# Query weights that carry the attention scale, and count tables finished in place by one VectorE operation each in the first layer norm

## The chip, the cores and the metric

One NeuronCore of a Trainium2 chip runs the whole program. The metric is the time of one execution on the device in microseconds (us). Engines are named TensorE (PE in the profile, its weight loads PEld), VectorE (DVE), ScalarE (ACT), GpSimd (POOL) and SyncE (SP); SPq and ACTq are the queues on which SP and ACT issue DMAs.

## The reference

A graph of 1250 nodes with 512 features and 21250 edges (self loops among them) passes through four transformer layers, then through one weighted aggregation:

```python
for i in range(4):
    y = cond_layer_norm(x, cond, s1[i], b1[i])          # scale and shift from a condition per node
    q = (y @ wq[i] + bq[i]).reshape(N, 4, 128) * 128 ** -0.5
    k = (y @ wk[i] + bk[i]).reshape(N, 4, 128);  v = (y @ wv[i] + bv[i]).reshape(N, 4, 128)
    scores = einsum('ehd,ehd->eh', q[src], k[dst])
    attn = softmax of scores over the edges of each src
    x = x + segment_sum(attn[:, :, None] * v[dst], src).reshape(N, 512) @ wo[i] + bo[i]
    y = cond_layer_norm(x, cond, s2[i], b2[i])
    x = x + relu(y @ m_w1[i] + m_b1[i]) @ m_w2[i] + m_b2[i]
x1 = layernorm(x0 + x)
out = layernorm(x1 + segment_sum(edge_weight * x1[src], dst) @ W.T)
```

Several edges may join the same two nodes. The softmax over edges equals a dense softmax over all 1250 x 1250 pairs if the logarithm of each pair's edge count is added to its score, with a very large negative number where there is no edge.

## The kernel before

**Tables.** The first 185 us turn the edge list into two dense tables of ten tiles of 128 x 1250 each, in SBUF: `CW[:, 0]` holds edge counts, `CW[:, 1]` summed edge weights. TensorE multiplies one-hot matrices, VectorE adds the sums into the tables (L1084 to L1092). Before that the tables are filled with zeros; seven tiles of the weight half are filled by DMA from an eighth (`ZERO_BY_DMA`, L400), and behind these two small fills of `stacks` go out on the same queue (L402, L404). VectorE's first addition waits for all nine (`zero_dma`, L1066). The semaphore `tables_done` (L1160) ends the stage.

**From counts to what the mask adds.** ScalarE takes `Ln(2 * count + 2^-60)` of each count tile in place (`log_counts`, L814, in the order `L_ORDER`), SP stores it to the DRAM tensor `l_table` (L492). When all ten are stored (`l_stored`, L496), SP loads the first four into the four buffers `Lr` (L498), then issues `load_bo(0)` (L449), then the layer's `load_stacks` (L440, L442: semaphore `stacks2_in`). In layer 0, head 0, VectorE finishes each tile in its `Lr` buffer with `count_table` (L1163 to L1168): `scalar_tensor_tensor` takes `min(2e27 * log, log)`, which leaves the logarithm of a real count as it is and drives that of no edge far down, and `tensor_scalar` subtracts ln 2 and divides by `SCALE`. SP stores the result to `l_table` and loads the next tile into the buffer (L510, L514). From head 1 on ScalarE's queue reloads `Lr` from `l_table` (L853, in `exp`).

**One layer.** Layer norm row tiles 0 to 9 go through VectorE (`center`, `norm`), TensorE (`turn_y`), ScalarE (`y_hi_`) and VectorE again (`y_lo_`): every operand of a product is held as a rounded part and a residue ("hi" and "lo"), and a product takes three matmuls (`mm3`, L1498). Between the tiles TensorE runs the jobs of `JOBS_AT`: values of tile t (`v0` to `v7`, later `v8` and `v9`) and the five query-key blocks of head 0 (`qk0` to `qk4`). For each job ScalarE rounds from PSUM (`v_hi_`, `qk_hi_`) and VectorE makes the residue (`v_lo_` at L1236, `qk_lo_` at L1228). Then `pe.wait_ge(stacks2_in, ...)` and `wait("qk_split", GROUPS)` (L1818, L1819) stand in front of `scores_a(0, 0, 0)`. For each of 40 pairs of head and row tile, TensorE makes scores, VectorE's `mask` (L1249) adds `Lr`, multiplies by `-SCALE` and takes the row's minimum, ScalarE's `exp` follows, and the transposed result is multiplied with the values. The MLP follows with the same pattern.

**Order of work.** Each engine runs one program written out by hand; the order in it is the order of issue, and semaphores tie the engines together. GpSimd makes the residues of the weights: `first_rest` for the first six pieces of layer 0 (behind `tables_done`), `rest` for all others, and adds `bo_rows` to x (`add_bo`, L650).

**Memory.** `Lr` is allocated where `CW` begins; `q_hi`, `q_lo`, `k_hi`, `k_lo`, `bo_rows` and the `wo` parts lie over count tiles 4 to 9, and `yT` and others over the weight tiles. So `qk_hi_` in layer 0 waits for the stores of the tiles it overwrites (`QK_STORES`), `y_hi_` for those of the weight tables (`w_stored`).

Of the kernel before, what the change touches and what calls it, by code (L numbers as in the profile page):

```python
# [17 lines left out]
ALU = mybir.AluOpType  # L18
# [120 lines left out]
def build(nc, T, out):  # L139
    ctx = ExitStack()  # L140
    with ctx:
# [57 lines left out]
        Lr = sb("Lr", [P, LBUFS, NP], F32)  # L199
# [103 lines left out]
        tables_done, log_made, log_fell, l_made = (sem(n) for n in ("tables_done", "log_made", "log_fell", "l_made"))  # L303
# [3 lines left out]
        l_out = [sem(f"l_out{i}") for i in range(LBUFS)]  # L307
# [80 lines left out]
        def _(sp):  # L388
# [10 lines left out]
            for t in ZERO_BY_DMA:  # L399
                sp.dma_start(CW[:, 1, t, :], CW[:, 1, ZERO_SOURCE, :]).then_inc(zero_dma, 16)  # L400
# [4 lines left out]
                         zeros[SLOTS * C16:STACK, 0:(KINDS - 1 - S2) * D].rearrange("p (k d) -> p k d", d=D)).then_inc(zero_dma, 16)  # L405
            sp.wait_ge(ones_set, 1)
# [83 lines left out]
            for n, t in enumerate(L_ORDER):  # L490
                sp.wait_ge(log_made, n + 1)
                sp.dma_start(l_dram[t], CW[:, 0, t, :]).then_inc(l_stored[L_STORE[n]], 16)  # L492
                if n in (1, 2):
                    store_weights(n + 2)
            for i, count in enumerate(L_STORES):
                sp.wait_ge(l_stored[i], 16 * count)  # L496
            for i in range(LBUFS):
                sp.dma_start(Lr[:, i, 0:N], l_dram[i]).then_inc(l_in[i], 16)  # L498
            load_bo(0)

            def layer(l, ahead):
# [4 lines left out]
                if l == 0:  # L506
                    for i in range(NT + 1):
                        if i < NT:
                            sp.wait_ge(l_made, i + 1)
                            sp.dma_start(l_dram[i], Lr[:, i % LBUFS, 0:N]).then_inc(l_out[i % LBUFS], 16)  # L510
                        if i:
                            sp.wait_ge(l_out[(i - 1) % LBUFS], 16 * ((i - 1) // LBUFS + 1))
                            sp.wait_ge(S["masked"], START + i)
                            sp.dma_start(Lr[:, (i - 1) % LBUFS, 0:N], l_dram[(i + 3) % NT]).then_inc(l_in[(i - 1) % LBUFS], 16)  # L514
                        if i == 4:
                            load_piece(l, AHEAD_PIECES + 2)
# [4 lines left out]
                for n in range(AHEAD_PIECES + 2 + (l == 0), PER["piece_split"]):  # L521
# [32 lines left out]
        def _(pool):  # L554
# [73 lines left out]
            def layer(l, ahead):  # L628
# [45 lines left out]
                if l == 0:  # L674
                    pool.wait_ge(log_made, NT)
# [51 lines left out]
        def _(act):  # L727
# [88 lines left out]
            def layer(l, ahead):  # L816
# [28 lines left out]
                def exp(i):  # L845
# [40 lines left out]
                def piece_hi(n, after=0):  # L886
# [10 lines left out]
                    act.activation(hi, raw, ACT.Copy).then_inc(S["piece_hi"], 1)  # L897
# [67 lines left out]
            for n in range(2):  # L965
# [4 lines left out]
                act.activation(y_tile(n)[0], bank(5 + n % 2).rearrange("p (k c) -> p k c", k=KT), ACT.Copy).then_inc(S["y_hi"], 1)  # L970
            for l in range(LAYERS):
# [25 lines left out]
        def _(dve):  # L997
# [206 lines left out]
            def layer(l, ahead):  # L1204
# [34 lines left out]
                def mask(i):  # L1239
# [4 lines left out]
                    if l == 0 and i < NT:  # L1244
                        dve.wait_ge(l_made, i + 1)
# [3 lines left out]
                    dve.tensor_tensor_reduce(prob[:, i % 3, 0:N], ps[:, off:off + N], Lr[:, i % LBUFS, 0:N], -SCALE, BIG,  # L1249
# [724 lines left out]
```

## Time and profile before

| what | value |
|---|---|
| median of 3 runs | 1889.81 us (1889.56 to 1890.45) |
| the profiled execution's own time | 1889.3 us |
| its span | 1886.0 us, 30946 instructions |
| PE busy | 1758.1 us (93%) |
| DVE busy | 1274.2 us (68%) |
| ACT busy | 904.3 us (48%) |
| POOL busy | 407.9 us (22%) |
| chain that ended last, by engine | PE 76%, DVE 13%, issue 5%, ACT 2%, DMA 1% |

The span is what the profiler saw of one execution; the time holds some 3.3 us around it. Busy is the sum of an engine's instructions, with the share of the span. The chain goes back from the last instruction, at each step to what released it.

### The profile page before, as it was taken

How to read it: one execution, taken by the hardware profiler on the slowest of the kernel's cores; microseconds unless marked ns; L12 is line 12 of the kernel's file. 1: busy time of each engine (PE TensorE's matmuls, PEld its weight loads, DVE VectorE, ACT ScalarE, POOL GpSimd, SP SyncE). 2: the span in 40 equal slices, each digit the busy share in tenths (PEclk: the TensorE clock that was granted, in tenths of full speed). 3: DMA queues.
4: the chain of work that ended last, by engine and by line, in shares of the span. 5: the costliest groups of instructions: out<-in, count | busy, mean ns of one | idle time of the engine just before them, and what ended most of it. 6: DMA issues, size and time to landing. Idle time of an engine off the chain costs nothing.

```text
span 1886.0 us, 30946 instructions
## 1 busy us (share of the span) xinstructions
PE 1758.1 (93%) x11841; PEld 1505.9 (80%) x11841; DVE 1274.2 (68%) x2424; ACT 904.3 (48%) x1464; POOL 407.9 (22%) x525
## 2 busy tenths in 40 slices
PE   4765988999999999999999999999999999999898
PEld 3664767888888888888888888887878888888777
DVE  8999676755866466667755766767556567585744
ACT  9886443544543345455523544545325445453221
POOL 3223220000173200000652000004721000036201
PEclk9899999999999999999999999999999999999899
DMA  3040943422320133223210422422104223241121
GB/s 124 2 129 22 354 156 118 153 91 77 129 68 23 58 106 126 88 94 115 84 33 19 145 93 81 134 88 94 34 16 132 88 94 126 88 131 63 41 81 70
DMA packets 65903, 177.59 MB, mean 94 GB/s; under 512 B 6182, under 2 KB 24475, under 8 KB 65752
## 3 DMA queue, kind: packets, MB, share of 16 engines
q10 hardware_dynamic: 21600, 96.01, 15.2%
q1 hardware_dynamic: 44156, 79.61, 12.9%
q8 instruction: 95, 1.56, 0.3%
q14 instruction: 52, 0.42, 0.1%
HBM read 147.60 MB, written 23.39 MB: 91 GB/s over the span
## 4 chain that ended last, share of the span: by engine, by line
PE 76%; DVE 13%; issue 5%; ACT 2%; DMA 1%; DVEq 1%; SPq 1%; POOL 1%; POOLq 0%; ACTq 0%
PE ps L1498 66%; PE ps L1718 8%; DVE prob L1249 2%; DVE onehot L1053 2%; PE ps L1638 2%; DVE PT_lo L1265 1%; DVE CW L1086 1%; DVE CW L1088 1%; DVE CW L1084 1%; DVE CW L1092 1%; DVE Lr L1166 1%; ACT PT_hi L866 1%; DMA piece<-in_L_gnn_m_w_dram 1%; PE ps L1934 1%; DVEq L1076 1%
## 5 line engine op out<-in xcount | busy, mean ns | idle before, releaser
L866 ACT ACTIVATE PT_hi<-ps 128x512 fp32r<-128x512 f32 x400 | 238.6, 597 | 244.7 <-PE ps L1718 244.0
L1265 DVE TENSOR_TENSOR PT_lo<-ps,PT_hi 128x512 fp32r<-128x512 f32 x400 | 273.8, 686 | 49.0 <-ACT PT_hi L866 41.3
L848 ACT ACTIVATE prob<-prob,nmax 128x1250 f32<-128x1250 f32 x160 | 214.0, 1337 | 151.6 <-DVE nmax L1249 151.6
L1718 PE MATMUL ps<-ident,prob 128*128 128x128 f32 x1600 | 248.3, 278 | 13.3 <-DVE PT_lo L1265 12.9
L1249 DVE CUSTOM_DVE_ANT_0 prob<-ps,Lr 128x1250 f32<-128x1250 f32 x160 | 232.3, 1452 | 33.0 <-PE ps L1498 31.4
L1718 PEld LDWEIGHTS ps<-ident,prob 128*128 128x128 f32 x1600 | 181.6, 140 | 80.6 <-DVE PT_lo L1265 60.1
L1498 PE MATMUL ps<-PT_hi,v_hi 128*128 128x256 f32 x800 | 228.4, 285 | 6.2 <-DVE PT_lo L1265 6.2
L1498 PE MATMUL ps<-PT_lo,v_hi 128*128 128x256 f32 x800 | 226.1, 283 | 0.0
L1498 PE MATMUL ps<-PT_hi,v_lo 128*128 128x256 f32 x800 | 225.9, 282 | 0.0
L1498 PE MATMUL ps<-yT,wqk_hi 128*128 128x512 f32 (+1 forms) x768 | 213.0, 364 | 1.9 <-DVE k_lo L1228 1.9
L1498 PE MATMUL ps<-k_hi,q_hi 128*128 128x512 f32 (+2 forms) x480 | 192.3, 401 | 0.6
L1498 PE MATMUL ps<-k_hi,q_lo 128*128 128x512 f32 (+2 forms) x480 | 170.2, 355 | 0.0
L1498 PE MATMUL ps<-k_lo,q_hi 128*128 128x512 f32 (+2 forms) x480 | 169.9, 354 | 0.0
L1498 PE MATMUL ps<-win,onehot 128*128 128x112 bf16 x1680 | 99.3, 222 | 66.8 <-DVE CW L1092 58.9
L1498 PEld LDWEIGHTS ps<-PT_hi,v_hi 128*128 128x128 f32 x800 | 152.7, 191 | 8.2 <-DVE PT_lo L1265 5.7
L646 POOL TENSOR_TENSOR wo_lo<-piece,wo_hi 128x512 fp32r<-128x512 f32 x16 | 20.4, 1276 | 635.1 <-ACT wo_hi L897 635.1
L1498 PEld LDWEIGHTS ps<-PT_lo,v_hi 128*128 128x128 f32 x800 | 152.8, 191 | 0.1
L1498 PEld LDWEIGHTS ps<-PT_hi,v_lo 128*128 128x128 f32 x800 | 152.7, 191 | 0.0
L1498 PEld LDWEIGHTS ps<-win,onehot 128*128 128x128 bf16 x1680 | 91.7, 103 | 74.5 <-issue 68.3
L1279 DVE SCALAR_TENSOR_TENSOR x<-ps,rnorm,x 128x512 f32<-128x512 f32 x160 | 119.3, 745 | 44.8 <-PE ps L1498 44.7
L1498 PEld LDWEIGHTS ps<-yT,wqk_hi 128*128 128x128 f32 x768 | 132.0, 189 | 21.2 <-issue 2.3
L1498 PE MATMUL ps<-yT,wqk_lo 128*128 128x512 f32 (+1 forms) x384 | 137.1, 357 | 0.0
(200 smaller groups left out, 3709.1 us busy)
## 6 DMA issues: line engine op xcount, KB each, us to landing
Lr<-l_table ACTq DMA_DIRECT2D x150, 625.0 KB, 3.8
Lr<-l_table SPq DMA_DIRECT2D x14, 625.0 KB, 5.0
piece<-in_L_gnn_m_w_dram SPq DMA_DIRECT2D x32, 256.0 KB, 2.7
w_table<-CW SPq DMA_DIRECT2D x5, 1250.0 KB, 12.1
l_table<-CW SPq DMA_DIRECT2D x10, 625.0 KB, 11.7
l_table<-Lr SPq DMA_DIRECT2D x10, 625.0 KB, 3.8
prob<-w_table SPq DMA_DIRECT2D x10, 625.0 KB, 3.9
x<-in_x_dram SPq DMA_DIRECT2D x2, 2304.0 KB
```

Source lines behind the costliest of these rows:

```text
L646: pool.tensor_tensor(lo, raw, hi.bitcast(F32), ALU.subtract).then_inc(S["piece_split"], 1)
L848: act.activation(buf, buf, ACT.Exp, bias=nmax[:, i % 4:i % 4 + 1], scale=-1.0, accum_out=rsum[:, i % 4:i % 4 + 1]).then_inc(S["exped"], 1)
L866: act.activation(o, i, ACT.Copy).then_inc(S["pt_hi"], 1)
L1053: m = dve.tensor_scalar(onehot[:, j % SBUFS, b, :], iota_h[:], eT[:, 0, b, group], None, ALU.is_equal)
L1076: base = dve.value_load(grow_i[0:1, bass.ds(i * UNROLL_G + j, 1)], min_val=0, max_val=N - WIN)
L1084: dve.tensor_tensor(weights, weights, sums[:, 1], ALU.add).then_inc(e_chain, 1)
L1249: dve.tensor_tensor_reduce(prob[:, i % 3, 0:N], ps[:, off:off + N], Lr[:, i % LBUFS, 0:N], -SCALE, BIG, ALU.add, ALU.min, nmax[:, i % 4:i ...
L1265: dve.tensor_tensor(lo, i, hi.bitcast(F32), ALU.subtract).then_inc(S["pt_split"], 1)
L1279: dve.scalar_tensor_tensor(out=x[:, t, :], in0=bank(wo_bank(h, t)), scalar=rnorm[:, i % 8:i % 8 + 1], in1=x[:, t, :], op0=ALU.mult, op1=AL ...
L1498: return pe.matmul(o, a, b, start=start, stop=stop)
L1638: m = pe.transpose(bank(5 + n % 2, k * P, (k + 1) * P), y[:, k * P:(k + 1) * P], ident[:])
L1718: m = pe.transpose(bank(5 + n % 2, at * P, (at + 1) * P), prob[:, (NT * h + 2 * g + j) % 3, d * P:(d + 1) * P], ident[:])
```

## The change

The scale moves into the query side: query weights are multiplied by `SCALE` as ScalarE rounds them and, for the residue, on GpSimd by one more operation per query piece; the query bias is scaled as it is copied. The mask then adds the plain logarithm and multiplies by -1. The constant ln 2 is left out of the table, since a softmax doesn't see it. What remains per table is one `scalar_tensor_tensor`, here called a fall. It is done on the count tile itself, ahead of the store, in the course of layer 0's first layer norm at the places of `FALLS_AT`. `Lr` now has the pitch of the count tiles, so the buffers 0 to 3 are the count tiles 0 to 3, and the first four masks read them where they lie. The loads and second stores of SP are gone; ScalarE's queue loads the tiles from 4 on in head 0 too. The small zero fills of `stacks` go out ahead of the seven large ones.

```diff
-L_ORDER = (4, 5, 6, 7, 8, 0, 1, 2, 3, 9)
-L_STORE = (0, 0, 1, 1, 2, 3, 3, 3, 3, 3)
-L_STORES = (2, 2, 1, 5)
+L_ORDER = (4, 5, 6, 7, 8, 9, 0, 1, 2, 3)
+L_STORE = (0, 0, 1, 1, 2, 2, 3, 4, 5, 6)
+L_STORES = (2, 2, 2, 1, 1, 1, 1)
-ACT_L_AT = {1: (4,), 2: (5,), 3: (6,), 4: (7, 8), 5: (9,)}
+ACT_L_AT = {1: (6,), 2: (7,), 3: (8,), 4: (9,)}
+FALLS_AT = {"v0": (1, 2, 3), "qk2": (4,), "v5": (5,), "qk3": (6,), "qk4": (7, 8), "v7": (9,)}
...
-        Lr = sb("Lr", [P, LBUFS, NP], F32)
+        Lr = sb("Lr", [P, LBUFS, N], F32)
+        after_l = sb("after_l", [P, LBUFS * (NP - N)], F32)
...
+        def fallen(t):
+            return Lr[:, t, :] if t < LBUFS else CW[:, 0, t, :]
+
+        def is_query(n):
+            return QKO <= n < MLP1 and (n - QKO) % 3 == 0
...
-            for t in ZERO_BY_DMA:
-                sp.dma_start(CW[:, 1, t, :], CW[:, 1, ZERO_SOURCE, :]).then_inc(zero_dma, 16)
             zeros = CW[:, 1, ZERO_SOURCE, :].bitcast(BF16)
...
+            for t in ZERO_BY_DMA:
+                sp.dma_start(CW[:, 1, t, :], CW[:, 1, ZERO_SOURCE, :]).then_inc(zero_dma, 16)
...
+            for s in l_in:
+                sp.sem_inc(s, 16)
...
             for n, t in enumerate(L_ORDER):
-                sp.wait_ge(log_made, n + 1)
-                sp.dma_start(l_dram[t], CW[:, 0, t, :]).then_inc(l_stored[L_STORE[n]], 16)
+                sp.wait_ge(log_fell, n + 1)
+                sp.dma_start(l_dram[t], fallen(t)).then_inc(l_stored[L_STORE[n]], 16)
                 if n in (1, 2):
                     store_weights(n + 2)
             for i, count in enumerate(L_STORES):
                 sp.wait_ge(l_stored[i], 16 * count)
-            for i in range(LBUFS):
-                sp.dma_start(Lr[:, i, 0:N], l_dram[i]).then_inc(l_in[i], 16)
             load_bo(0)
...
-                if l == 0:
-                    for i in range(NT + 1):
-                        if i < NT:
-                            sp.wait_ge(l_made, i + 1)
-                            sp.dma_start(l_dram[i], Lr[:, i % LBUFS, 0:N]).then_inc(l_out[i % LBUFS], 16)
...
+                    if is_query(n):
+                        link(pool.tensor_scalar(raw, raw, SCALE, None, ALU.mult))
                     pool.tensor_tensor(lo, raw, hi.bitcast(F32), ALU.subtract).then_inc(S["piece_split"], 1)
...
-                if l == 0:
-                    pool.wait_ge(log_made, NT)
...
-                    if l == 0 and i < NT:
-                        return
                     wait("masked", i + 1)
-                    act.dma_start(Lr[:, i % LBUFS, 0:N], l_dram[(i + LBUFS) % NT]).then_inc(l_in[i % LBUFS], 16)
+                    if l == 0 and i < LBUFS:
+                        act.wait_ge(l_stored[3 + i], 16)
+                    act.dma_start(Lr[:, i % LBUFS, :], l_dram[(i + LBUFS) % NT]).then_inc(l_in[i % LBUFS], 16)
...
-                    act.activation(hi, raw, ACT.Copy).then_inc(S["piece_hi"], 1)
+                    act.activation(hi, raw, ACT.Copy, scale=SCALE if is_query(n) else 1.0).then_inc(S["piece_hi"], 1)
...
+            for i in (4, 5):
+                log_counts(i)
             for l in range(LAYERS):
                 layer(l, l < LAYERS - 1)
...
-            def count_table(i):
-                buf = Lr[:, i % LBUFS, 0:N]
-                dve.wait_ge(l_in[i % LBUFS], 16 * (i // LBUFS + 1))
-                dve.scalar_tensor_tensor(out=buf, in0=buf, scalar=FALL, in1=buf, op0=ALU.mult, op1=ALU.min).then_inc(log_fell, 1)
-                dve.wait_ge(log_fell, i + 1)
-                dve.tensor_scalar(buf, buf, LN2, 1.0 / SCALE, ALU.subtract, ALU.mult).then_inc(l_made, 1)
+            def fall(n):
+                logs = CW[:, 0, L_ORDER[n], :]
+                dve.wait_ge(log_made, n + 1)
+                dve.scalar_tensor_tensor(out=fallen(L_ORDER[n]), in0=logs, scalar=FALL, in1=logs, op0=ALU.mult, op1=ALU.min).then_inc(log_fell, 1)
...
-                    dve.tensor_tensor_reduce(prob[:, i % 3, 0:N], ps[:, off:off + N], Lr[:, i % LBUFS, 0:N], -SCALE, BIG,
+                    dve.tensor_tensor_reduce(prob[:, i % 3, 0:N], ps[:, off:off + N], Lr[:, i % LBUFS, :], -1.0, BIG,
...
                 def job_lo(name):
+                    if l == 0:
+                        for n in FALLS_AT.get(name, ()):
+                            fall(n)
...
                     center(step)
+                    if l == 0 and step == 2:
+                        fall(0)
                     y_lo_(step - 2)
                     norm(step)
```

The ten calls of `count_table` in VectorE's layer 0 (two ahead of the jobs of tile 9, one behind `mask(0)`, one behind `v_lo_(9)`, six in the groups of head 0) are removed, as is the rest of SP's loop of layer 0.

## Rows read from the trace of the kernel before

**Rows 1.** VectorE's timeline, layer 0: start us, us, operation [idle before <-releaser]

```profile
197.06 0.69 DVE L1236 TENSOR_TENSOR v_lo<-ps,v_hi 128x512 fp32r<-128x512 f32 x1 [3.18 <-ACT v_hi L843]
...
199.07 0.69 DVE L1200 TENSOR_TENSOR yT<-ps,yT 128x512 fp32r<-128x512 f32 x1 [0.66 <-ACT yT L825]
...
241.34 1.46 DVE L1249 CUSTOM_DVE_ANT_0 prob<-ps,Lr 128x1250 f32<-128x1250 f32 x1 [0.59 <-PE ps L1498]
...
309.83 0.75 DVE L1228 SCALAR_TENSOR_TENSOR q_lo<-ps,bias,q_hi 128x512 fp32r<-128x512 f32 x1 [2.20 <-ACT q_hi L835]
```

**Rows 2.** VectorE's timeline, the same moments of layer 1, and `v_lo(6)`

```profile
599.64 0.69 DVE L1236 TENSOR_TENSOR v_lo<-ps,v_hi 128x512 fp32r<-128x512 f32 x1 [3.07 <-ACT v_hi L843]
...
634.68 0.69 DVE L1236 TENSOR_TENSOR v_lo<-ps,v_hi 128x512 fp32r<-128x512 f32 x1 [2.14 <-ACT v_hi L843]
...
641.80 1.46 DVE L1249 CUSTOM_DVE_ANT_0 prob<-ps,Lr 128x1250 f32<-128x1250 f32 x1 [0.57 <-PE ps L1498]
...
696.97 0.75 DVE L1228 SCALAR_TENSOR_TENSOR q_lo<-ps,bias,q_hi 128x512 fp32r<-128x512 f32 x1 [2.20 <-ACT q_hi L835]
```

**Rows 3.** The two lines of `count_table`: durations in ns, min/median/max

```profile
L1166 DVE SCALAR_TENSOR_TENSOR Lr<-Lr x10: 1448/1451/2207, 227.0 to 299.7; 128x1250 f32<-128x1250 f32 x10
L1168 DVE TENSOR_SCALAR Lr<-Lr x10: 810/812/1773, 228.5 to 301.2; 128x1250 f32<-128x1250 f32 x10
```

**Rows 4.** TensorE's timeline, layer 0: values of tile 2, first matmul of the scores

```profile
200.76 0.58 PE L1498 MATMUL ps<-wv_hi,yT 128*128 128x512 f32 x1
...
239.22 0.39 PE L1498 MATMUL ps<-k_hi,q_hi 128*128 128x512 f32 x1
```

**Rows 5.** GpSimd's timeline, layer 0

```profile
185.35 4.97 POOL L588 TENSOR_TENSOR wv_lo<-wv_raw,wv_hi 128x512 fp32r<-128x512 f32 x4 [9.00 <-DVE viol L1160]
190.28 2.52 POOL L588 TENSOR_TENSOR wqk_lo<-wqk_raw,wqk_hi 128x512 fp32r<-128x512 f32 x2
...
230.20 13.41 POOL L650 TENSOR_TENSOR x<-x,bo_rows 128x512 f32<-128x512 f32 x10 [4.19 <-DMA bo_rows<-in_L_gnn_bo_dram]
```

**Rows 6.** VectorE's timeline: two operations of `count_table` beside GpSimd's additions

```profile
230.72 1.77 DVE L1168 TENSOR_SCALAR Lr<-Lr 128x1250 f32<-128x1250 f32 x1
...
242.72 2.21 DVE L1166 SCALAR_TENSOR_TENSOR Lr<-Lr 128x1250 f32<-128x1250 f32 x1
```

**Rows 7.** Timeline of SP's queue behind the last store of a logarithm

```profile
222.10 0.44 SPq L449 DMA_DIRECT2D bo_rows<-in_L_gnn_bo_dram  x1
222.59 0.57 SPq L440 DMA_DIRECT2D stacks_sb<-w_stack  x1
223.20 0.50 SPq L442 DMA_DIRECT2D stacks_sb<-b_stack  x1
```

**Rows 8.** The second stores of the tables (L510): issue to landing

```profile
DMA to landing us min/median/max: 3.0/3.8/5.4
```

**Rows 9.** DMA issues by line: count, KB each, median us to landing

```profile
l_table<-CW SPq DMA_DIRECT2D x10, 625.0 KB, 11.7
...
piece<-in_L_gnn_wo_dram SPq DMA_DIRECT2D x16, 256.0 KB, 2.6
...
bo_rows<-in_L_gnn_bo_dram SPq DMA_DIRECT2D x4, 256.0 KB, 3.2
```

**Rows 10.** TensorE's timeline, table stage, behind a long wait

```profile
49.13 2.96 PE L1498 MATMUL ps<-win,onehot 128*128 128x112 bf16 x30 [7.68 <-DVE CW L1092]
```

**Rows 11.** Stretches: busy us per engine (instructions), then PEclk, DMA share, GB/s

```profile
49.00:56.00 7.00, 6.71 (x79) 6.44 (x80) 6.06 (x15) 5.49 (x5) 2.41 (x3) 0.57 0.01 2
...
168.00:175.00 7.00, 5.41 (x77) 5.09 (x78) 6.73 (x16) 3.16 (x3) 5.48 (x12) 0.78 0.00 0
...
195.00:200.00 5.00, 5.00 (x25) 3.69 (x25) 2.28 (x4) 2.43 (x3) 0.00 (x0) 1.00 1.02 406
...
236.00:242.00 6.00, 6.00 (x31) 4.99 (x30) 2.23 (x4) 2.73 (x4) 6.00 (x6) 1.00 0.01 3
```

**Rows 12.** Waits before 30 us: who for whom, us in total, times, longest

```profile
DVE CW L1084 <- DMA stacks_sb<-CW: 1.8, 1, 1.8
```

More of the change, by code:

```diff
@@ L12 @@
-import math
 from contextlib import ExitStack
@@ L302, in build @@
         g_chain, g_onehot, g_sum = (sem(n) for n in ("g_chain", "g_onehot", "g_sum"))
-        tables_done, log_made, log_fell, l_made = (sem(n) for n in ("tables_done", "log_made", "log_fell", "l_made"))
+        tables_done, log_made, log_fell = (sem(n) for n in ("tables_done", "log_made", "log_fell"))
         w_stored = [sem(f"w_stored{i}") for i in range(len(W_PARTS))]
@@ L306, in build @@
         l_stored = [sem(f"l_stored{i}") for i in range(len(L_STORES))]
-        l_out = [sem(f"l_out{i}") for i in range(LBUFS)]
         l_in = [sem(f"l_in{i}") for i in range(LBUFS)]
@@ L520, in layer @@
                 load_b2(l)
-                for n in range(AHEAD_PIECES + 2 + (l == 0), PER["piece_split"]):
+                for n in range(AHEAD_PIECES + 2, PER["piece_split"]):
                     load_piece(l, n)
@@ L587, in first_rest @@
                 _, hi, lo = piece_parts(n)
+                if is_query(n):
+                    link(pool.tensor_scalar(first_raw(n), first_raw(n), SCALE, None, ALU.mult))
                 pool.tensor_tensor(lo, first_raw(n), hi.bitcast(F32), ALU.subtract).then_inc(S["piece_split"], 1)
@@ L645, in rest @@
                     raw, hi, lo = piece_parts(n)
+                    if is_query(n):
+                        link(pool.tensor_scalar(raw, raw, SCALE, None, ALU.mult))
                     pool.tensor_tensor(lo, raw, hi.bitcast(F32), ALU.subtract).then_inc(S["piece_split"], 1)
@@ L745, in biases @@
                 act.wait_ge(bias_turned, 1)
-                act.activation(bias_all[:].rearrange("p k l t -> p (k l t)"), bank(7, 0, BIAS_ROWS), ACT.Copy)\
-                   .then_inc(bias_copied, 1)
+                of_all = bias_all[:].rearrange("p k l t -> p (k l t)")
+                act.activation(of_all[:, 0:LAYERS * KT], bank(7, 0, LAYERS * KT), ACT.Copy, scale=SCALE)
+                act.activation(of_all[:, LAYERS * KT:BIAS_ROWS], bank(7, LAYERS * KT, BIAS_ROWS), ACT.Copy).then_inc(bias_copied, 1)
             def row_hi(i):
@@ L758, in first_hi @@
                 _, hi, _ = piece_parts(n)
-                act.activation(hi, first_raw(n), ACT.Copy).then_inc(S["piece_hi"], 1)
+                act.activation(hi, first_raw(n), ACT.Copy, scale=SCALE if is_query(n) else 1.0).then_inc(S["piece_hi"], 1)
             def sines():
@@ L1243, in mask @@
                         wait("turned", 5 * g + (5 if j else 3))
-                    if l == 0 and i < NT:
-                        dve.wait_ge(l_made, i + 1)
+                    if l == 0 and i < LBUFS:
+                        dve.wait_ge(log_fell, NT - LBUFS + i + 1)
                     dve.wait_ge(l_in[i % LBUFS], l * (16 * H * NT // LBUFS) + 16 * (i // LBUFS + 1))
@@ L1306, in layer @@
                         stats(NT - 1)
-                if l == 0:
-                    for i in range(2):
-                        count_table(i)
                 for name in JOBS_AT[NT - 1]:
@@ L1312, in layer @@
                 mask(0)
-                if l == 0:
-                    count_table(2)
                 recip(0)
@@ L1318, in layer @@
                 v_lo_(9)
-                if l == 0:
-                    count_table(3)
                 for h in range(H):
@@ L1351, in layer @@
                                 mask(i)
-                            if l == 0 and h == 0 and r in (2, 4) and 4 <= i + 1 + r // 4 < NT:
-                                count_table(i + 1 + r // 4)
                         if not last:
```

7 lines of the change are left out of this document (removed).

## The prediction

> **What bounds the kernel now.** I read the page first: TensorE is busy for nearly all of the span except its first eighth, so a change to VectorE's tables can pay only where TensorE waits for VectorE. Then the chain that ended last, cut to 180 to 330 us: in layer 0 it leaves TensorE for the two lines of `count_table` again and again, in no other layer. Last the VectorE timeline of layer 0 and, as a control, of layer 1, which runs the same program without count tables. The reader is to compare three moments in each: the first value residue `v_lo(0)`, the first `mask`, and the first `q_lo` of head 1 [rows 1, 2]. From `v_lo(0)` to `mask(0)` layer 0 takes 241.34 - 197.06 = 44.28 us, layer 1 641.80 - 599.64 = 42.16; from `mask(0)` to head 1's `q_lo` 68.49 against 55.17. So the tables cost 2.12 + 13.32 = 15.4 us of path. Their own work is 10 x (1.45 + 0.81) = 22.6 us [rows 3]; 7 of it lies beside other work.
>
> **What the change removes.** All ten pairs at these places, and with them ten stores and fourteen loads of the SP queue. If nothing replaced them, layer 0 would run as layer 1: **-15.4**. If the masks' tables had been free all along, nothing would be gained; the chain, which runs through both lines of `count_table`, excludes that.
>
> **What it adds on VectorE: ten single operations ("falls").** An operation of this kind took 1.45 us at the median [rows 3]. I place them by the timeline of layer 1, moved back by 599.64 - 197.06 = 402.58 us.
> Fall 0 stands between `center(2)` and `y_lo(0)`, where VectorE waits for ScalarE and, through it, for the landing of the first weight table, longer than a fall takes: hidden. Falls 4 and 5 stand ahead of `qk_lo(0,2)` and `v_lo(5)`, where VectorE again waits for ScalarE, and that for TensorE, longer than a fall takes: hidden. Fall 6 takes the first count table's old place and ends before `k_hi` of job 3 is there: hidden. Falls 7 and 8 stand between `v_lo(6)` and `qk_lo(0,4)`: they end at most 0.3 us late for it, while TensorE is in the values of tile 7. Falls 1 to 3 stand ahead of `v_lo(0)`: 3 x 1.4 = 4.2 us (each starts a little before the one ahead has drained) in an idle of 3.18, with 0.66 more ahead of `y_lo(2)` [rows 1], and TensorE takes up the values of tile 2 at 200.76, 1 us after that residue's end at 199.76 [rows 4]: hidden by themselves.
>
> Falls 0 to 3 meet GpSimd, though. GpSimd runs six weight residues from 185.35 to 192.80 [rows 5], and the change adds a scaling operation to the fifth (its price is not in the trace; I take 1.0, and 1.28, a residue's time [rows 5], bounds it above). Two operations of the old tables that met GpSimd's ten additions of `bo_rows` took 1.77 instead of 0.81 and 2.21 instead of 1.45 [rows 6]: they waited for the end of the GpSimd instruction in progress. Fall 0 meets the third residue 0.2 us before its end. It holds up the fourth, so the six and the scaling end near 196.8, fall 1 (from 193.85) waits 0.3 us and fall 2 a whole residue, 1.25. VectorE then starts `v_lo(0)` at 193.85 + 4.2 + 1.55 = 199.6, 2.5 us late, and ends `y_lo(2)` at 201.5; TensorE stands **+0.8**. From below the term is 0 (no meeting), from above 3 (three whole residues, 3.8 us, in place of 1.55).
> The Trainium skill, SBUF — State Buffer, section Who interferes with whom, calls this an exclusive lock: a VectorE instruction with two SBUF inputs and a GpSimd instruction that reads SBUF block each other for a whole instruction, whichever was issued first. It speaks against moving the falls here: with the worst order of issue it would make the sum 1887.7 instead of 1885.5; the two meetings in this trace agree with it.
>
> **What it moves: the end of the SP queue's stores.** This is the term that decides. Before, all ten tables were stored right behind their logarithms, and after waiting for all of them SP issued `load_bo(0)` at 222.10 and the two loads of `stacks2_in` at 222.59 and 223.20 [rows 7]. TensorE waits for `stacks2_in` in front of the first scores of layer 0, and arrived 16 us later, at 239.22 [rows 4]. Now each store waits for its fall, SP still waits for all stores before `load_bo(0)`, and fall 9 is the last but one thing VectorE does before the scores:
> `v_lo(6)` ends at 634.68 + 0.69 - 402.58 = 232.8 [rows 2]; falls 7 and 8 end at 235.6, the two small residues of `qk_lo(0,4)` at 236.4, fall 9 at 237.8. A store of a table from SBUF landed after 3.0 to 5.4 us, median 3.8 [rows 8]: 241.6. SP then needs 0.5 us for `load_bo` and 0.6 for the first stack load [rows 7], so the loads go out at 242.1 and 242.7. Their own landing is not shown; the nearest rows are a weight piece (2.6) and the row broadcast (3.2) [rows 9]. I take 2.6, as the first is of like size and pattern: 244.7 to 245.3, say 244.9. TensorE would have been there at 239.22 - 2.12 = 237.1. **+7.8** (6.8 to 9.6).
>
> **What the stall costs beyond itself.** After TensorE had stood for 7.68 us, its next 30 one-hot matmuls took 2.96 us [rows 10], and the granted clock was 0.57 over the 7 us from there (the level of 1.2 GHz for most of it); over the 7 us from another pause's end at 168 it was 0.78 [rows 11]. That is 7 x 0.43 = 3.0 and 7 x 0.22 = 1.5 us of lost clock. Before the change TensorE comes to the scores without a pause. **+2.2** (1.5 to 3).
>
> **Late next.** `load_bo` lands about 245 instead of before 230.2, so the ten additions on GpSimd (13.41 us [rows 5]) end near 258.5. The first consumer, `add_wo(0,0)`, comes some 20 us after `mask(0)`, near 268; the first weight residue of `wo`, 13 us after it, near 261: both hidden. The additions now lie beside the first two `recip`s, whose second operation has two SBUF inputs: **+0.3** (0 to 1.3).
>
> **At no cost.** Scaling in ScalarE's copies is the same instruction with another constant. GpSimd's 16 scalings cost at most 1.28 us each, in an engine that is busy for 22% of the span and waits for ScalarE ahead of nearly every weight residue; uncovered, each would cost that. The two logarithms moved ahead lie in ScalarE's wait for TensorE before `v_hi(0)`. The bias copy becomes two short ones, ahead of one-hots that VectorE is late for. In the later layers table loads, masks and buffers run as before. The zero fills: VectorE's first addition waited 1.8 us for the last small fill [rows 12]; the same bytes now end with a large one, so -0.5 to +0.5, and I take 0.
> The stores of weight tables 3 and 4 now follow falls 1 and 2, 5 to 6 us later. The DMA engines are busy at 1.02 until 200 us [rows 11] with what was issued ahead of them, so their place in the line stays: 0.
>
> **Sum.** -15.4 + 7.8 + 2.2 + 0.8 + 0.3 = -4.3 us. The profiled execution took 1889.3 us (span 1886.0 and 3.3 around it), which gives 1885.0; the median of the runs is 0.5 above the profiled one, so **1885.5**. All low ends give -15.4 + 6.8 + 1.5 - 0.5 = -7.6, all high ends -15.4 + 9.6 + 3 + 3 + 1.3 + 0.5 = +2.0; as not all fall together, this case's own range is 1882 to 1889.
>
> **Rivals.**
> No stall: the stacks are in before TensorE comes, because the last falls run earlier than I place them or the small loads land at once. For it speaks only that the loads had 16 us to spare; against it, that the order on SP is fixed and the last store alone takes 3 us. Time: 1889.8 - 15.4 + 0.8 + 0.3 = 1875.5.
> The store of the last table lands late: one place, SP's wait for `l_stored`. The stores behind the logarithms landed after 11.7 us [rows 9], because they queued behind one another and behind the weight tables. With 11.7 for 3.8 the stall grows by 7.9 and the time is 1893.4, slower than before. It turns slower from a landing of 8.1 us on, and by 0.2% from 11.9. Against it: from 236 to 242 us the DMA engines moved next to nothing [rows 11], and of the new falls only three stores come in the ten microseconds before.
> The weight-table stores lose their place: were the DMA line empty at 195 us, parts 3 and 4 would land some 5.5 us later, `y_hi(4)` would hold up ScalarE, and TensorE would stand up to 5 us: 1890.5, no change.
>
> **How the numbers follow.** The stall as worked out 0.76, no stall 0.10, late store 0.05, lost place 0.09. A difference of 0.2% (3.8 us, about what a measurement of this kernel can tell from none) lies at 1886.0 and 1893.6. Of the first case some 0.46 lies below 1886.0 and 0.30 above; with "no stall" faster has 0.56; same takes 0.30, the lost place and part of the late store: 0.40; slower 0.04. The range of 1880 to 1889.5 leaves out "no stall" and both late cases' upper ends.
>
> **What would show it.** TensorE idle of 7 to 9 us right before the first scores of layer 0, ended by the DMA of `stacks_sb`; a granted clock near half in the microseconds after; from `mask(0)` to head 1's `q_lo` about 55 to 58 us; falls 1 to 3 between `norm(3)` and `v_lo(0)`, at least one over 2 us; the additions of `bo_rows` starting near 245. I am wrong if TensorE reaches the scores after the stacks, if the falls hold up `y_lo(2)` by more than 3 us, or if the loop over edge groups before 185 us changes its length.

## The result and the profile after

The changed kernel took 1884.02 us (median of 7 runs, 1883.37 to 1885.82) against 1889.81 us of the kernel before (7 runs, 1886.95 to 1892.3): ratio 0.9973, 95% interval 0.9962 to 0.9984, faster by a little more than what can be told from no change. The profiled execution took 1885.5 us, its span 1883.7.

One cut of layer 0 serves for every run below: the end of the tables (VectorE's write of `viol`), TensorE's first matmul of the scores, `mask(0)`, head 1's first `q_lo`, the end.

| kernel | tables end | tables to scores | of it wait before the scores | scores to mask(0) | mask(0) to q_lo | q_lo to end |
|---|---|---|---|---|---|---|
| before | 185.21 | 54.01 | 0 | 2.12 | 68.49 | 1576.17 |
| after | 186.71 | 60.77 | 7.88 | 3.78 | 56.18 | 1576.26 |
| stacks_before_wait | 184.79 | 57.86 | 4.93 | 3.77 | 55.93 | 1575.35 |
| stacks_early | 186.26 | 52.80 | 0 | 2.11 | 56.37 | 1575.16 |
| old_fill_order | 186.28 | 61.32 | 8.42 | 3.77 | 56.07 | 1576.06 |
| scale_only | 185.06 | 56.35 | 0 | 2.11 | 67.84 | 1576.24 |
| pool_gate | 185.85 | 52.02 | 0 | 2.11 | 56.15 | 1576.47 |
| gate_bo | 185.92 | 52.86 | 0 | 2.11 | 56.54 | 1576.77 |
| gate_bo_spread | 185.63 | 54.63 | 0 | 2.11 | 55.97 | 1576.26 |
| bo_short | 185.88 | 52.74 | 0 | 2.12 | 55.26 | 1576.30 |
| falls_short | 186.79 | 51.92 | 0 | 2.11 | 56.14 | 1576.54 |
| gate_old_fill | 186.14 | 51.03 | 0 | 2.11 | 56.16 | 1576.26 |

From the end of the tables to head 1, after less before is: -1.12 us until TensorE is ready for the scores, +7.88 of waiting, +1.66 on the scores, -12.31 in head 0, together -3.89. In the profile the tables themselves ended 1.50 us later, which makes the spans differ by 2.3 us only. The tables' end lay between 184.79 and 186.79 us over these twelve executions, so a difference of 1.5 us can't be put down to the change; nor can one of 1.6 us behind head 1's `q_lo`, where all twelve run the same work but for the scalings.

VectorE's timeline of the kernel after (start us, us, operation, and in brackets the idle time ahead and who ended it) answers to [rows 1] (L1165 is the fall, L1233 `v_lo`, L1197 `y_lo`, L1246 the mask, L1254 `recip`'s second operation, L1225 `q_lo`):

```profile
195.29 5.89 DVE L1165 SCALAR_TENSOR_TENSOR CW<-CW 128x1250 f32<-128x1250 f32 x3
201.10 0.68 DVE L1233 TENSOR_TENSOR v_lo<-ps,v_hi 128x512 fp32r<-128x512 f32 x1
...
202.36 0.68 DVE L1197 TENSOR_TENSOR yT<-ps,yT 128x512 fp32r<-128x512 f32 x1
...
235.03 2.82 DVE L1165 SCALAR_TENSOR_TENSOR Lr<-CW 128x1250 f32<-128x1250 f32 x2
...
238.56 1.45 DVE L1165 SCALAR_TENSOR_TENSOR Lr<-CW 128x1250 f32<-128x1250 f32 x1
...
251.26 1.46 DVE L1246 CUSTOM_DVE_ANT_0 prob<-ps,Lr 128x1250 f32<-128x1250 f32 x1 [10.30 <-PE ps L1491]
...
254.42 1.34 DVE L1254 SCALAR_TENSOR_TENSOR rnorm<-nmax,rinv 128x1 f32<-128x1 f32 x1
...
307.44 0.75 DVE L1225 SCALAR_TENSOR_TENSOR q_lo<-ps,bias,q_hi 128x512 fp32r<-128x512 f32 x1 [2.20 <-ACT q_hi L832]
```

Falls 1 to 3 take 5.89 us (2.06, 2.53 and 1.45 one by one) where three alone would take 4.2; fall 9 ends at 240.01; `mask(0)` comes 11 us later; the 254.42 row is an operation on one element per partition that takes 0.16 us elsewhere. Why `mask(0)` is late stands on SP's queue and on TensorE (same columns), to be read beside [rows 7] and [rows 4]:

```profile
230.89 9.46 SPq L499 DMA_DIRECT2D l_table<-Lr  x4
243.35 0.33 SPq L456 DMA_DIRECT2D bo_rows<-in_L_gnn_bo_dram  x1
243.74 0.58 SPq L447 DMA_DIRECT2D stacks_sb<-w_stack  x1
244.37 0.46 SPq L449 DMA_DIRECT2D stacks_sb<-b_stack  x1
```

```profile
247.48 0.80 PE L1491 MATMUL ps<-k_hi,q_hi 128*128 128x512 f32 x1 [7.88 <-DMA stacks_sb<-b_stack]
```

SP issues the last store behind fall 9 and takes up its next work at 243.35; the second stack load is issued at 244.37 and TensorE starts at 247.48, having been ready at 239.60. The clock then, in the view of stretches (columns as in [rows 11]), is at its lower level:

```profile
247.00:251.00 4.00, 3.52 (x11) 2.87 (x11) 0.00 (x0) 0.00 (x0) 4.00 (x4) 0.50 0.35 114
251.00:256.00 5.00, 4.98 (x23) 3.97 (x21) 3.21 (x5) 2.03 (x3) 5.00 (x5) 0.96 0.37 124
```

GpSimd, beside [rows 5], and TensorE's waits from 184 to 241 us (who for whom, us in total, times, longest):

```profile
186.85 6.20 POOL L584 TENSOR_TENSOR wv_lo<-wv_raw,wv_hi 128x512 fp32r<-128x512 f32 x4 [9.00 <-DVE viol L1159]
193.14 1.52 POOL L583 TENSOR_SCALAR wqk_raw<-wqk_raw 128x512 f32<-128x512 f32 x1
194.74 3.75 POOL L584 TENSOR_TENSOR wqk_lo<-wqk_raw,wqk_hi 128x512 fp32r<-128x512 f32 x2
...
247.00 12.47 POOL L648 TENSOR_TENSOR x<-x,bo_rows 128x512 f32<-128x512 f32 x10 [18.64 <-DMA bo_rows<-in_L_gnn_bo_dram]
```

```profile
PE ps L1491 <- POOL wv_lo L584: 1.1, 1, 1.1
...
PE ps L1491 <- DVE yT L1197: 0.4, 1, 0.4
```

The two waits say that GpSimd, held up by fall 0, made TensorE wait for a weight residue, and that `y_lo(2)` was late for it as well.

### The profile page after: what moved, and what is told of

It is laid out like the page before. It is cut to its first block, busy times and chain, and to the rows that moved or that the text cites. A ratio compares the mean times of both kernels' runs of the same rounds, so it can differ in the third digit from the quotient of the medians.

```text
span 1883.7 us, 30938 instructions
## 1 busy us (share of the span) xinstructions
PE 1761.6 (94%) x11841; PEld 1510.1 (80%) x11841; DVE 1268.0 (67%) x2414; ACT 904.1 (48%) x1465; POOL 432.6 (23%) x541
## 4 chain that ended last, share of the span: by engine, by line
PE 78%; DVE 12%; issue 4%; ACT 2%; DMA 1%; DVEq 1%; POOL 1%; SPq 1%; POOLq 0%; ACTq 0%
PE ps L1491 67%; PE ps L1711 9%; DVE onehot L1052 2%; PE ps L1631 2%; DVE prob L1246 1%; DVE PT_lo L1262 1%; DVE CW L1085 1%; DVE CW L1087 1%; DVE CW L1083 1%; DVE CW L1091 1%; ACT PT_hi L863 1%; DMA piece<-in_L_gnn_m_w_dram 1%; PE ps L1927 1%; DVEq L1075 0%; DMA CW<-CW 0%
## 5 line engine op out<-in xcount | busy, mean ns | idle before, releaser
L1246 DVE CUSTOM_DVE_ANT_0 prob<-ps,Lr 128x1250 f32<-128x1250 f32 x160 | 232.3, 1452 | 42.6 <-PE ps L1491 40.8
```

## The experiments

Four runs took up the wait, the fills and the scaling; six more, built on the best of these, the small terms.

**stacks_early.** One load leaves its place behind the stores.

```diff
             start_rows(0)
+            load_stacks(0, slice(S2, CKINDS, 2), slice(S2, CKINDS, 2), stacks2_in)
...
-                sp.wait_ge(S["m2_ready"], START + l * NT)
-                load_stacks(l, slice(S2, CKINDS, 2), slice(S2, CKINDS, 2), stacks2_in)
+                if l:
+                    sp.wait_ge(S["m2_ready"], START + l * NT)
+                    load_stacks(l, slice(S2, CKINDS, 2), slice(S2, CKINDS, 2), stacks2_in)
```

> The kernel after, with one load moved: layer 0's second half of the one-hot stacks (stacks2_in) is issued right behind the first half, before the weight pieces, and no longer behind SP's waits for the ten stores. Theory (the wait of 7.88 us in front of layer 0's first scores is SP's order of work, and the low granted clock of the 4 us after it is that wait's consequence): the idle before the scores falls below 1 us, the scores-to-mask(0) stretch goes from 3.78 us back to about 2.1, and the span shortens by 7.9 + 1.7 = 9.6 us: about 1874.5 us, ratio to the kernel before 0.992. Rival A (something else, such as the falls on VectorE or the keys' residues, would hold the scores just as long): no change against the kernel after, 1884. Rival B (the clock falls there whatever TensorE did before): the stall goes but the 1.7 us stay: 1876.

Measured: 1874.59 us (5 runs, 1873.92 to 1874.65), ratio to the kernel before 0.9924 (0.9911 to 0.9936). TensorE's row of the scores has no bracket any more, and `mask(0)` follows in 2.11 us:

```profile
239.06 0.39 PE L1493 MATMUL ps<-k_hi,q_hi 128*128 128x512 f32 x1
```

```profile
241.17 1.46 DVE L1248 CUSTOM_DVE_ANT_0 prob<-ps,Lr 128x1250 f32<-128x1250 f32 x1 [0.59 <-PE ps L1493]
...
252.37 0.84 DVE L1256 SCALAR_TENSOR_TENSOR rnorm<-nmax,rinv 128x1 f32<-128x1 f32 x1
```

The wait was SP's order of work and nothing else, and the clock fell because of the wait: both rivals are out. 9.4 us of the change's gain had been given back there.

**stacks_before_wait.** The same load right behind the last store's issue.

```diff
+            load_stacks(0, slice(S2, CKINDS, 2), slice(S2, CKINDS, 2), stacks2_in)
             for i, count in enumerate(L_STORES):
                 sp.wait_ge(l_stored[i], 16 * count)
             load_bo(0)
```

> The kernel after, with the same load issued right behind the last store and before SP's waits for all stores: a smaller dose of the same remedy. The store of fall 9's table is issued at about 240.0 us in the profile of the kernel after; the two loads then at about 240.5 and 241.1, 3.3 us earlier than now. Theory of the order on SP: the wait before the scores is 7.9 - 3.3 = 4.6 us (3.5 to 5.5), the time 1880 to 1881. If the landing and not the issue is what counts (the loads queue behind the store on the same DMA engines): the wait stays above 6.5 us and the time above 1882. Does the clock fall after a shorter wait too: if it does, scores to mask(0) takes over 3 us again; if not, 2.1.

Measured: 1881.14 us (5 runs, 1879.61 to 1883.10), ratio 0.9963 (0.9950 to 0.9976). The wait:

```profile
242.65 0.79 PE L1493 MATMUL ps<-k_hi,q_hi 128*128 128x512 f32 x1 [4.93 <-DMA stacks_sb<-b_stack]
```

It shrank by 2.95 us with the issue, as the order on SP would have it: counted from the end of fall 9 the second load went out 3.35 us earlier, and TensorE started 3.5 us behind it instead of 3.1. The clock's price did not shrink. Scores to `mask(0)` took 3.77 us behind 4.93 us of waiting, 3.78 behind 7.88, 3.77 behind 8.42 (old_fill_order, below) and 2.11 behind none. In all three the first block of scores ran at 0.50 throughout, so this number can't tell them apart; the clock rose only behind that block. The whole price is read at TensorE's second block of scores, here in stacks_early, stacks_before_wait, after and old_fill_order:

```profile
243.76 0.40 PE L1493 MATMUL ps<-k_hi,q_hi 128*128 128x512 f32 x1
...
249.67 0.40 PE L1493 MATMUL ps<-k_hi,q_hi 128*128 128x512 f32 x1
...
254.09 0.40 PE L1491 MATMUL ps<-k_hi,q_hi 128*128 128x512 f32 x1
...
253.94 0.40 PE L1491 MATMUL ps<-k_hi,q_hi 128*128 128x512 f32 x1
```

From the start of the first block that is 4.70 us without a wait, and 7.02, 6.61 and 6.34 behind waits of 4.93, 7.88 and 8.42: 2.32, 1.91 and 1.64 us lost, the most behind the shortest wait.

**old_fill_order.**

```diff
+            for t in ZERO_BY_DMA:
+                sp.dma_start(CW[:, 1, t, :], CW[:, 1, ZERO_SOURCE, :]).then_inc(zero_dma, 16)
             zeros = CW[:, 1, ZERO_SOURCE, :].bitcast(BF16)
...
-            for t in ZERO_BY_DMA:
-                sp.dma_start(CW[:, 1, t, :], CW[:, 1, ZERO_SOURCE, :]).then_inc(zero_dma, 16)
```

> The kernel after, with the zero fills back in the order of the kernel before (large ones first). In the profile VectorE's first addition of a one-hot came at 18.86 us before and at 19.41 us after. If the order of the fills is what delayed it: first addition near 18.9, and 0.5 us off the time, 1883.5 against 1884.0, which these rounds can hardly separate from none. If the 1.5 us by which the tables ended later in the profile of the kernel after come from the fills through a shifted clock: 1.5 us. If they vary from execution to execution: nothing, and the ends of the tables scatter by 1 to 2 us over the runs of one kernel.

Measured: 1884.59 us (11 runs, 1882.13 to 1885.80), ratio 0.9976 (0.9968 to 0.9985), no different from after. VectorE's first addition, first of the kernel after, then of this one:

```profile
19.41 0.45 DVE L1083 TENSOR_TENSOR CW<-CW,ps 128x280 f32 x1 [2.40 <-DMA CW<-CW]
```

```profile
18.93 0.45 DVE L1083 TENSOR_TENSOR CW<-CW,ps 128x280 f32 x1 [1.91 <-DMA stacks_sb<-CW]
```

The order of the fills costs 0.5 us at that addition, and the tables end at 186.28 us all the same: over the twelve executions their end is 185.7 on average in the four with the old order and 186.0 in the eight with the new, within the scatter of either.

**scale_only.** The kernel before with the first part of the change alone.

```diff
+                if is_query(n):
+                    link(pool.tensor_scalar(first_raw(n), first_raw(n), SCALE, None, ALU.mult))
                 pool.tensor_tensor(lo, first_raw(n), hi.bitcast(F32), ALU.subtract).then_inc(S["piece_split"], 1)
...
-                act.activation(hi, first_raw(n), ACT.Copy).then_inc(S["piece_hi"], 1)
+                act.activation(hi, first_raw(n), ACT.Copy, scale=SCALE if is_query(n) else 1.0).then_inc(S["piece_hi"], 1)
...
-                dve.tensor_scalar(buf, buf, LN2, 1.0 / SCALE, ALU.subtract, ALU.mult).then_inc(l_made, 1)
+                dve.tensor_scalar(buf, buf, LN2, 1.0, ALU.subtract, ALU.mult).then_inc(l_made, 1)
```

> The kernel before, with only the first part of the change: the query weights and biases carry the scale, the count tables are still made by two operations each at their old places (the second one now only subtracts ln 2; the masks multiply by -1). Theory: the scalings cost nothing, as ScalarE's copies are the same instructions and GpSimd's sixteen extra operations of about 1.5 us lie in an engine with slack: 1889.8, within 0.1% of the kernel before. Rival: fifteen of the sixteen scalings stand ahead of a residue that TensorE waits for in every head: up to 15 x 1.5 = 23 us slower, or, where only some are exposed, anything between; then the change itself would be worth more without them.

Measured: 1889.15 us (12 runs, 1886.96 to 1894.12), ratio 1.0001 (0.9993 to 1.0010): the sixteen scalings cost nothing that shows, and 1.9 us at most by the interval. Its stretch from the tables to the scores is 2.34 us longer than before's, with no wait of TensorE for GpSimd in it; over the first 14 us behind the tables' end the clock was 0.63 in it and 0.76 in before, and 1.5 us of the difference show in the first matmuls of job `qk4`, which come behind the same pause of 1.94 us in both kernels. Before, then scale_only:

```profile
233.30 0.47 PE L1498 MATMUL ps<-yT,wqk_hi 128*128 128x256 f32 x2 [1.94 <-DVE k_lo L1228]
```

```profile
233.97 0.62 PE L1506 MATMUL ps<-yT,wqk_hi 128*128 128x256 f32 x2 [1.94 <-DVE k_lo L1236]
```

The job's 24 matmuls up to the next job then take 2.95 us in the one and 4.46 in the other: the same pause, and the clock at either level.

**pool_gate** (on stacks_early, as all that follow).

```diff
             def first_rest(n):
+                if n == QKO:
+                    pool.wait_ge(log_fell, 4)
```

> The kernel stacks_early, and GpSimd holds back the scaling and the residues of its fifth and sixth weight pieces until falls 0 to 3 are done, so that falls 1 to 3 meet no GpSimd work. Theory (of the three falls' 5.96 us, 1.7 are waits for GpSimd instructions in progress): the three take 4.2 us, y_lo(2) ends 1.7 us earlier, TensorE's wait of 2.13 us for it shrinks to about 0.4, and the time falls by 1.7 us from 1874.6: 1872.9. Rival (the falls are that slow by themselves, or TensorE is bound elsewhere there): the three still take near 6 us, or they shorten and the scores start no earlier; 1874.6.

Measured: 1874.47 us (5 runs, 1874.10 to 1876.17), ratio 0.9920 (0.9907 to 0.9934). VectorE:

```profile
194.42 4.20 DVE L1169 SCALAR_TENSOR_TENSOR CW<-CW 128x1250 f32<-128x1250 f32 x3
198.53 0.68 DVE L1237 TENSOR_TENSOR v_lo<-ps,v_hi 128x512 fp32r<-128x512 f32 x1
```

4.20 us, as without a neighbour: the other 1.8 of stacks_early's 5.96 were waits for GpSimd. TensorE's wait for `y_lo(2)` is gone, yet the scores start only 0.78 us earlier, as TensorE was bound by its clock there: 0.50 in 190 to 195 us in this execution, 0.87 in that of stacks_early. No time can be told from this pair.

**gate_bo** (on pool_gate).

```diff
+                if n == 8:
+                    sp.wait_ge(l_stored[2], 16 * L_STORES[2])
+                    load_bo(0)
...
             for i, count in enumerate(L_STORES):
                 sp.wait_ge(l_stored[i], 16 * count)
-            load_bo(0)
```

> The kernel pool_gate, and load_bo(0) is issued when tables 8 and 9 are stored (bo_rows lies over table 8), ahead of the last table's store, instead of behind all stores. The rows then land near 241 us instead of 248, and GpSimd's ten additions run from 241 to 253.5 instead of 248 to 260.7. Theory (in stacks_early mask(0) to head 1's q_lo took 56.37 us against 55.17 of layer 1 because the additions hold up recip's second operations at 0.84, 0.72 and 0.37 us instead of 0.16 and, at their end, the residue wo_lo, for which TensorE waited 0.4 us): the wait for wo_lo goes, one or two of the three recips stay slow, 0.4 to 0.8 us gained, 1872.3. Rival (the 1.2 us have another cause): no change, 1872.9.

Measured: 1875.66 us (5 runs, 1875.05 to 1877.43), ratio 0.9927 (0.9913 to 0.9940): missed. The additions came 3.1 us earlier, and TensorE's wait for `wo_lo` went, but the two `recip`s that they met waited longer, and TensorE's waits for residues of VectorE behind them rose to 2.3 us from the 1.4 of pool_gate:

```profile
244.06 0.93 DVE L1260 SCALAR_TENSOR_TENSOR rnorm<-nmax,rinv 128x1 f32<-128x1 f32 x1
...
252.57 1.12 DVE L1260 SCALAR_TENSOR_TENSOR rnorm<-nmax,rinv 128x1 f32<-128x1 f32 x1
```

`mask(0)` to `q_lo` took 56.54 us, no less than the 56.15 of pool_gate.

**gate_bo_spread** (on gate_bo): `"v0": (1, 2), "v1": (3,)` in `FALLS_AT`.

> The kernel gate_bo with fall 3 moved from ahead of v_lo(0) to ahead of v_lo(1). Theory (two falls fit in VectorE's idle of 3.2 us ahead of v_lo(0); a third makes TensorE wait for y_lo(2)): that wait goes, but VectorE is busy without a break behind v_lo(1) too, so the next residue y_lo(4) is 1.4 us late instead, and table 7's store lands 4 us later, near the moment at which ScalarE needs its place for k_hi: between 0.4 us faster and 1 us slower than gate_bo. Rival (there is slack behind v_lo(1)): 0.4 us faster or more.

Measured: 1877.61 us (5 runs, 1875.36 to 1880.99), ratio 0.9939 (0.9925 to 0.9952), 2 us slower than gate_bo, for a reason that neither theory names: GpSimd's gate waits for fall 3 as well, so its residues began 3.1 us later, and TensorE's list of waits has a new line:

```profile
PE ps L1497 <- POOL wqk_lo L590: 2.4, 1, 2.4
```

What spreading the falls does by itself stays open.

**bo_short** (on stacks_early).

```diff
-                    pool.tensor_tensor(x[:, t, :], x[:, t, :], bo_rows[:], ALU.add).then_inc(S["bo_added"], 1)
+                    part = slice(0, D if l else 8)
+                    pool.tensor_tensor(x[:, t, part], x[:, t, part], bo_rows[:, part], ALU.add).then_inc(S["bo_added"], 1)
```

> The kernel stacks_early, but layer 0 adds only the first 8 of the 512 columns of bo_rows: the computation leaves out most of that addition, so that what GpSimd's ten additions cost beside head 0 can be read. Theory (they are the whole excess of layer 0 over layer 1 in that stretch): mask(0) to head 1's q_lo falls from 56.37 to 55.2 us, recip's second operation takes 0.16 us each time, and the time falls by 1.2 us to 1873.4. Rival (the loads of the count tables into Lr, which are new there in layer 0 alone, or the clock): it stays at 56.4, 1874.6.

Measured: `mask(0)` to `q_lo` 55.26 us against 56.37, and every `recip` short again; as time 1875.82 us (5 runs, 1873.79 to 1876.82), ratio 0.9925 (0.9911 to 0.9938), which doesn't show 1 us. By the stretch the additions are the excess of layer 0's head 0 over layer 1's 55.17.

```profile
243.90 0.16 DVE L1257 SCALAR_TENSOR_TENSOR rnorm<-nmax,rinv 128x1 f32<-128x1 f32 x1
...
251.93 0.16 DVE L1257 SCALAR_TENSOR_TENSOR rnorm<-nmax,rinv 128x1 f32<-128x1 f32 x1
```

**falls_short** (on stacks_early).

```diff
+                part = slice(0, 8 if n < 6 else N)
-                dve.scalar_tensor_tensor(out=fallen(L_ORDER[n]), in0=logs, scalar=FALL, in1=logs, op0=ALU.mult, op1=ALU.min).then_inc(log_fell, 1)
+                dve.scalar_tensor_tensor(out=fallen(L_ORDER[n])[:, part], in0=logs[:, part], scalar=FALL, in1=logs[:, part],
+                                         op0=ALU.mult, op1=ALU.min).then_inc(log_fell, 1)
```

> The kernel stacks_early, but falls 0 to 5 do only the first 8 of a table's 1250 columns (falls 6 to 9 are whole): for six tables the computation leaves out the cut of the empty counts' logarithms on the other columns, so that what falls 0 to 3 cost on the path can be read. Theory (the ten operations are hidden but for the 0.8 us of falls 1 to 3 with GpSimd): from the end of the tables to the first scores 52.0 us instead of 52.8, the time 0.8 us shorter than stacks_early: 1873.8. Rival (fall 0, which holds up the weight residue for which TensorE waited 1.2 us, and falls 4 and 5 cost too): 51.0 us or less, 1872.5.

Measured: tables to scores 51.92 us against 52.80, but at unlike clocks: over the first 14 us behind the tables' end it was granted 0.76 here and 0.88 in stacks_early; as time 1874.72 us (5 runs, 1873.83 to 1875.57), ratio 0.9922 (0.9909 to 0.9936). The execution of bo_short, with whole falls and 0.76, is the one to compare with: 52.74 - 51.92 = 0.82 us for falls 0 to 5. TensorE's waits in bo_short, then here, say which falls:

```profile
192.38 0.58 PE L1494 MATMUL ps<-stacks_sb,cstack 100*128 100x512 bf16 x1 [1.42 <-POOL wv_lo L586]
...
202.27 0.39 PE L1494 MATMUL ps<-stacks_sb,cstack 100*128 100x512 bf16 x1 [0.52 <-DVE yT L1200]
```

```profile
193.00 0.61 PE L1495 MATMUL ps<-stacks_sb,cstack 100*128 100x512 bf16 x1 [1.12 <-DVE yT L1201]
```

The weight residues come in 4.97 us here, and TensorE still waits 1.12 us at the same place, for `y_lo(0)`: fall 0 costs 0.30 at this clock, and the rival that it costs more is out. The other 0.52 is the wait for `y_lo(2)` behind falls 1 to 3.

**gate_old_fill** (pool_gate with the fills as in old_fill_order).

> The kernel pool_gate with the zero fills in the order of the kernel before. Theory (two small gains that the traces showed one by one, 0.8 us at the falls and 0.5 us at VectorE's first addition, add up): first addition at 18.9 us, tables to scores 52.0 us, 1873.3 us. Rival (the clock of the stretch from 95 to 200 us, which differed from execution to execution in every kernel so far, is worth more than either): 1874 to 1875, no different from stacks_early.

Measured: 1874.74 us (5 runs, 1873.83 to 1876.64), ratio 0.9925 (0.9911 to 0.9938): the rival. From the tables' end on it is the program of pool_gate, and its stretch to the scores is 51.03 us instead of 52.02. The stretches of pool_gate, then of gate_old_fill:

```profile
190.00:195.00 5.00, 3.60 (x12) 2.67 (x11) 4.82 (x7) 4.39 (x5) 2.19 (x1) 0.50 1.03 416
195.00:200.00 5.00, 5.00 (x25) 3.87 (x24) 5.00 (x6) 2.69 (x4) 1.30 (x1) 0.94 1.01 401
```

```profile
190.00:195.00 5.00, 3.66 (x17) 2.86 (x16) 4.82 (x7) 4.13 (x6) 2.47 (x2) 0.91 1.01 410
195.00:200.00 5.00, 5.00 (x27) 3.63 (x26) 5.00 (x5) 3.38 (x5) 1.01 (x1) 1.00 1.02 404
```

The stretch from 190 to 195 us, in which TensorE pauses often, ran at 0.50 in nine of the twelve executions and at 0.87 to 0.95 in three. Sorted by the mean granted clock over the first 14 us behind the tables' end, tables to scores (without the wait before the scores) fall into line, one execution each:

| clock | falls 1 to 3 beside GpSimd | held apart from it |
|---|---|---|
| 0.63 to 0.64 | 52.89 (after), 52.93 (stacks_before_wait), 52.90 (old_fill_order) | 52.86 (gate_bo) |
| 0.76 | 52.74 (bo_short) | 52.02 (pool_gate) |
| 0.88 | 52.80 (stacks_early) | 51.03 (gate_old_fill) |

Beside GpSimd the stretch takes the same time at each of these clocks; held apart it follows the clock. So the meeting cost next to nothing in the kernel after as profiled, 0.7 us at 0.76 and 1.8 at 0.88. Down the last column the clock alone moves the stretch by 1.8.

stacks_early is the version to keep: one load moved, 0.9924 of the time before, and nothing tried on top of it is measurably better.

## Why the prediction was right, and where it was not

It gave 1885.5 us and 1884.02 came. Its steps, against the cut of the profile:

- **The count tables off the path, -15.4.** Shown. With its price at `y_lo(2)` the stretch to the scores was to shorten by 1.32 us and did by 1.12, or by 54.01 - 52.74 = 1.27 between two executions of like clock, 0.76 (before and bo_short); head 0 was to come down from 68.49 to layer 1's 55.17, came to 56.18, and came to 55.26 once the additions were out of the way too (bo_short).
- **The wait before the scores, +7.8.** Measured 7.88, from the cause named: two stack loads queued on SP behind the store of a table that VectorE finishes last. The agreement to 0.1 us is luck, as its pieces were off in ways that cancel: SP got past the last store 3.34 us after fall 9's end (3.8 taken), TensorE started 3.1 us after the second load's issue (some 2.2 taken), and TensorE was ready 0.4 us ahead of fall 9's end (0.7 taken). Moving the load took the wait away, and moving it a part of the way took away a part.
- **The clock behind the wait, +2.2 (1.5 to 3).** Measured 1.66 up to `mask(0)` and 1.91 on TensorE up to its second block of scores: mis-sized by 0.3 to 0.5, within its bounds.
- **Falls 1 to 3 against GpSimd, +0.8 (0 to 3).** They took 5.89 us, 5.75 by the prediction, and 4.20 without GpSimd (pool_gate), which shows the meeting. What it costs depends on the clock, as at a higher one TensorE comes earlier and the same lateness costs more: next to nothing at 0.64, that of the profile of after, 52.74 - 52.02 = 0.72 at 0.76, that of the trace which the prediction was worked out from, and 52.80 - 51.03 = 1.77 at 0.88. At 0.88 TensorE waited 0.36 us for `y_lo(2)` even in gate_old_fill, so that three falls without GpSimd are not "hidden by themselves" there. By the Trainium skill's page SBUF — State Buffer, section Who interferes with whom, the port pair that such instructions share is an exclusive lock; the traces agree, with 0.61 us lost by fall 1, 1.08 by fall 2 and nothing by fall 3. The worst order of issue, three whole residues and 3 us on the path, did not come. Of the two meetings of [rows 6], which the prediction counts for the rule on two SBUF inputs, only the 242.72 row has two; the 230.72 row is an operation with one.
- **Fall 0 "hidden".** Nearly. It lengthened GpSimd's four residues from 4.97 [rows 5] to 6.20 us, and TensorE's wait of 1.1 us ended with the last of them, at 193.05. Without the fall it would have waited for `y_lo(0)`, which ended at 192.80: 0.25 us (0.30 between bo_short and falls_short). The prediction had not looked at who waits for that residue.
- **`recip` beside the additions, +0.3 (0 to 1.3).** Mis-sized: head 0 took 1.0 us more than layer 1's; the last 0.25 us of the low clock lie in that stretch too. The first `recip` waited 1.2 us, `v_lo(8)` with it, and TensorE 0.5 us for that. In stacks_early, where three `recip`s were held up, bo_short lays 1.1 of the 1.2 us on the additions.
- **GpSimd's scalings, nothing.** Shown by scale_only, within the 1.9 us of its interval. But one scaling takes 1.52 us, more than the 1.28 that the prediction called a bound from above: another operation is no bound.
- **The fills, 0 (-0.5 to +0.5).** The first addition came 0.55 us later, just outside, and the tables' end doesn't show it.

Of the rivals, "no stall" and the late store are refuted by the rows of SP and TensorE; that the weight-table stores lose their place is not seen, since TensorE has no wait behind a late `y_hi`. What was missed altogether is the scatter: the end of the tables moves by 2 us and the stretch behind it, without the falls' meeting, by 1.8 with the clock, so the sum's -4.3, the -3.89 of the cut, the -2.3 of the spans and the -5.8 of the medians are all readings of one change. The kernel before had medians of 1888.53, 1889.58 and 1889.08 us in the three later series (23, 9 and 9 runs); which of these readings is nearest is open to about 1 us.

## What to carry to other kernels

When work is moved to a later moment, follow every queue that waits for its end: here ten VectorE operations moved well, and a small load that had nothing to do with them, issued in order behind their stores, took back 9.4 of some 14 us. Ask of each in-order queue what stands behind the new wait and whether it must. For terms near 1 us compare a stretch between two events of the profile, in executions whose clock there is alike; medians of five runs with a scatter of 2 us don't see them.

## What the runs showed of the hardware

- The granted clock was 0.50 (1.2 GHz) behind each of three waits of TensorE before the scores. Up to the second block of scores that cost 2.32 us behind a wait of 4.93, 1.91 behind 7.88 and 1.64 behind 8.42: no more behind a longer wait. The same matmuls behind the same pause of 1.94 us ran at 1.00 in one execution (before) and partly at 0.50 in another (scale_only, 235 to 237 us), 2.95 against 4.46 us.
- A VectorE operation on one element per partition with two SBUF inputs is held up by GpSimd's additions like a large one: 0.16 us alone, 1.34 us beside them (after), 0.84 in stacks_early.
- GpSimd multiplies a 128x512 tile by a constant in 1.52 us, while four subtractions of two such tiles took 4.97 [rows 5].
